# A graph network's last stage: three small jobs moved from VectorE to ScalarE, and the two best gates taken from the logits

## The chip, the cores and the metric

One Trainium2 chip, one of its cores. The metric is the time on the device in microseconds (us). A difference of about 0.2% is what a measurement of this kernel can tell from no change.

## What is computed

A graph network of two layers on 6250 nodes with 256 features and 100000 edges sorted by their destination. Each layer adds a graph convolution and a token mixer, and then a small mixture of experts. The change lies in the last of the kernel's stages, which holds the second layer's graph attention (softmax over the edges that arrive at a node, four heads), the end of its mixer, and its experts. Cut to that:

```python
# attention over edges, per head; a node has an edge to itself too
e      = leaky_relu(a_src[src] + a_dst[dst], 0.2)
e_max  = segment_max(e, dst)
ex     = exp(e - e_max[dst])
out    = segment_sum(ex * h[src], dst) / segment_sum(ex, dst) + bias

# experts: softmax over four logits, the two best, softmax over these two
gates      = softmax(x @ gW + gb)
topv, topi = top_k(gates, 2)
topw       = softmax(topv)
out        = shared(x) + sum(topw * experts(x)[topi])
```

## The kernel before

The nodes stand in 49 tiles of 128. The edges of a tile are gathered in 18 steps of 128: `layer1_outputs` has them in `messages` (three buffers of 128 x 18 x 268), each row a source's 256 features and then its four attention logits, where later the four exponentials stand, as `sums` multiplies 260 columns at a time. All loops over tiles are written out.

The order of work is written by hand. `turns` goes through turns -1 to 52, and in each through a string of items `name@late`; an item does tile (turn - late). Each engine has a string of its own (DVE_ORDER for VectorE, ACT_ORDER for ScalarE, PE_ORDER for TensorE), and the engines meet only by semaphores, so each runs its instructions strictly in that order. SP has one of its own for plain loads and stores. GpSimd (the POOL queue) issues the 18 gathers of the next tile (L1819), and between its first five and its other thirteen stands `roots`: it bounds four sums (`bounded`, L1828), takes their power -0.5 (L1830) and makes two factors from them (L1832, L1833). Where the profile shows `roots` behind all 18 gathers, it has waited for ScalarE's squares (L1897) there.

VectorE in a turn: `build` (the one-hot matrix spread_h, L1979), `exponents` (L2028 to L2039: the edge's logit minus its node's maximum, bounded by 0, into z), `finish` (L2053 to L2064: divides the sums), `scan` (L1987: running maximum along the edges), `norm` (L2090, waits for `roots`), `tangent` (L2069), `scale` (L2047 and L2048, in two halves: features times exponential, and the exponentials copied into columns 256 to 259), `last_of_run` (L1991 to L1996: three bf16 parts of the maxima, its casts are L1664, L1668 and L1672 of the helper `split_bf16`), `gate_1` (L2108 to L2112), `sum_up` (L2073 to L2086), `gate_2` (L2116 to L2125), `node_max` (L2003 to L2022: among others the mark L2006, which puts -1e30 where a node has no edge in a step), `gate_3` (L2129 to L2138), `weigh` (L2142, L2144), `attend` (L2095 to L2104), `outputs` (L2150).

TensorE: `scores`, `residual`, `turn_run` (L2198), `st0`, `st1`, `st2` (L2192, 6 transposes each), `turned` (L2257), `layer_1` (L2265, L2270, L2273), `pick` (L2204, waits for last_of_run), `sums` (L2221, 36 matmuls, waits for scale), `layer_2` (L2279, L2281), `lift0`, `fetch`, `turn_weighed`, `outputs`, `turn_mixed`, `lift1`.

ScalarE around the change: `expand` (L1849), `rows` (L1853), `exps` (L1871), `st0` (L1858), `elu` (L1875, L1877), `xf_turned` (L1925), `st1`, `scale`, `square4`, `tanh`, `layer_1`, `st2`, `gates` (L1937), `picks` (L1863), `relu`, `ratios` (L1941). `exps` is one activation over 76 columns: 72 of the edges, four of the nodes' own.

The gates: gate_1 makes the logits' negated maximum, ScalarE the exponentials and their sum, gate_2 the reciprocal of the sum, the products, the eight largest (`max`), the gap between the two best for ScalarE, and their places (`max_index`).

Of the kernel before, what the change touches and what calls it, by code (L numbers as in the profile page):

```python
# [20 lines left out]
ALU = mybir.AluOpType  # L21
ACT = mybir.ActivationFunctionType
AX = mybir.AxisListType

P = 128
N = 6250
D = 256
# [1647 lines left out]
def layer1_outputs(nc, g):  # L1675


    with ExitStack() as ctx:
# [16 lines left out]
        own_den = sb("e_ownden", [P, 4])  # L1695
        fetched, fetched_sum = sb("e_fetched", [P, STEPS, 24]), sb("e_fetchedsum", [P, STEPS, 8])
        z = sb("e_z", [P, S4 + 4])
        ex = sb("e_ex", [P, 2, S4 + 4])
        agg, den = sb("e_agg", [P, D]), sb("e_den", [P, 4])
        b_gat = sb("e_bgat", [P, D])  # L1700
        gat_neg, gat = sb("e_gatneg", [P, D]), sb("e_gat", [P, D])
# [19 lines left out]
        g_w, g_b = sb("e_gw", [P, 2, 4]), sb("e_gb", [P, 4])  # L1721
        hid_s, hid_x, hid_s2 = sb("e_hids", [P, 2, P]), sb("e_hidx", [P, 4, P]), sb("e_hids2", [P, P])
        hid_x2, hid_x2t = sb("e_hidx2", [P, D]), sb("e_hidx2t", [P, 2, P])
        gate, gate_e, gate_m, gate_s = sb("e_gate", [P, 8]), sb("e_gatee", [P, 4]), sb("e_gatem", [P, 1]), sb("e_gates", [P, 1])
        top, best, best_f, gap, ratio, share = sb("e_top", [P, 8]), sb("e_best", [P, 8], U32), sb("e_bestf", [P, 8]), sb("e_gap", [P, 1]), sb("e_ratio", [P, 1]), sb("e_share", [P, 2])
        weight, second, weight_t = sb("e_weightx", [P, 5]), sb("e_second", [P, 4]), sb("e_weightt", [5, P])
        result = sb("e_result", [P, 2, D])
# [117 lines left out]
        def _(act):  # L1845
# [14 lines left out]

            def picks(t):
                act.wait_ge(s["picked_done"], t + 1)
                act.copy(picked[:, :, :], row_ps[:, 0:STEPS * 13].rearrange("p (j n) -> p j n", j=STEPS)).then_inc(s["picked_ready"], 1)  # L1863

            def fetches(t):
                act.wait_ge(s["fetched_done"], t + 1)
# [1 line left out]

            def exps(t):
                act.wait_ge(s["z_ready"], t + 1)  # L1870
                act.activation(ex[:, t % 2, :], z[:, :], ACT.Exp).then_inc(s["ex_ready"], 1)  # L1871

            def elu(t):
                act.wait_ge(s["agg_ready"], t + 1)
# [59 lines left out]

            def gates(t):
                act.wait_ge(s["gate_max"], t + 1)
                act.activation(gate_e[:, :], gate[:, 0:4], ACT.Exp, bias=gate_m[:, :], accum_out=gate_s[:, :]).then_inc(s["gate_exp"], 1)  # L1937

            def ratios(t):
# [23 lines left out]
        def _(dve):  # L1963
# [35 lines left out]
            def node_max(t):  # L1999

                dve.wait_ge(own_in[t % 4], uses(t, 4))
                a_dst = g.a_dst[:, t, :]
                dve.tensor_copy(per_node[:, 0:4], a_dst)  # L2003
                dve.wait_ge(s["picked_ready"], t + 1)
                dve.tensor_tensor(picked_sum[:, :, :], picked[:, :, 0:4], picked[:, :, 4:8], ALU.add)
                dve.tensor_scalar(absent[:, :, :], picked[:, :, 12:13], -1.0, BIG, ALU.add, ALU.mult)  # L2006
                dve.drain()
                dve.tensor_tensor(picked_sum[:, :, :], picked_sum[:, :, :], picked[:, :, 8:12], ALU.add)
                dve.drain()
                dve.tensor_tensor(picked_sum[:, :, :], picked_sum[:, :, :], absent[:, :, :].broadcast_to([P, STEPS, 4]), ALU.add)  # L2010
                dve.drain()
                dve.tensor_reduce(top_src[:, :], picked_sum[:, :, :].rearrange("p j h -> p h j"), AX.X, ALU.max)
                dve.drain()
                dve.tensor_tensor(top_src[:, :], top_src[:, :], a_dst, ALU.add)
                dve.drain()
                dve.scalar_tensor_tensor(top_src[:, :], top_src[:, :], 0.2, top_src[:, :], ALU.mult, ALU.max)
                dve.drain()
                dve.tensor_tensor(per_node[:, 4:8], top_src[:, :], own[:, t % 4, D + 4:D + 8], ALU.max)
                dve.drain()
                dve.tensor_tensor(z[:, S4:S4 + 4], own[:, t % 4, D + 4:D + 8], per_node[:, 4:8], ALU.subtract)  # L2020
                split_bf16(dve, [node_h[:, k, :] for k in range(3)], per_node[:, :], node_rest[:, :])
                dve.drain()  # L2022
                dve.sem_inc(s["nodeh_ready"], 1)

            def exponents(t):
                mine = score[:, t % 2, :, :]
                dve.wait_ge(s["fetched_ready"], t + 1)
                dve.tensor_tensor(fetched_sum[:, :, :], fetched[:, :, 0:8], fetched[:, :, 8:16], ALU.add)  # L2028
                dve.drain()
                dve.tensor_tensor(fetched_sum[:, :, :], fetched_sum[:, :, :], fetched[:, :, 16:24], ALU.add)  # L2030
                dve.drain()
                dve.tensor_tensor(mine, mine, fetched_sum[:, :, 0:4], ALU.add)
                dve.drain()
                dve.scalar_tensor_tensor(mine, mine, 0.2, mine, ALU.mult, ALU.max)
                dve.drain()
                dve.tensor_tensor(mine, mine, fetched_sum[:, :, 4:8], ALU.subtract)
                dve.drain()

                dve.tensor_scalar(z[:, 0:S4], mine.rearrange("p j h -> p (j h)"), 0.0, None, ALU.min).then_inc(s["z_ready"], 1)  # L2039

            def scale(t):
                dve.wait_ge(s["ex_ready"], t + 1)
                for half in range(2):
                    part = slice(half * HALF, half * HALF + HALF)
                    e = ex[:, t % 2, half * HALF * 4:(half + 1) * HALF * 4]
                    features = messages[:, t % 3, part, 0:D].rearrange("p j (h n) -> p j h n", h=4)
                    dve.tensor_tensor(features, features, e.rearrange("p (j h) -> p j h", h=4).unsqueeze(3).broadcast_to([P, HALF, 4, 64]), ALU.mult)  # L2047
                    dve.tensor_copy(messages[:, t % 3, part, D:D + 4], e.rearrange("p (j h) -> p j h", h=4)).then_inc(s["scaled"], 1)  # L2048

            def finish(t):  # L2050
                mine = own[:, t % 4, :]
                own_ex = ex[:, t % 2, S4:S4 + 4]
                dve.tensor_tensor(heads(mine[:, 0:D]), heads(mine[:, 0:D]), wide(own_ex, 64), ALU.mult)  # L2053
                dve.tensor_tensor(own_den[:, :], mine[:, D + 8:D + 12], own_ex, ALU.mult)
                dve.drain()
# [50 lines left out]
            def gate_1(t):  # L2106
                dve.wait_ge(s["gates_done"], t + 1)
                dve.tensor_tensor(gate[:, 0:4], fetch_ps[:, 440:444], g_b[:, :], ALU.add)  # L2108
                dve.drain()
                dve.tensor_reduce(gate_m[:, :], gate[:, 0:4], AX.X, ALU.max)  # L2110
                dve.drain()
                dve.tensor_scalar(gate_m[:, :], gate_m[:, :], -1.0, None, ALU.mult).then_inc(s["gate_max"], 1)  # L2112

            def gate_2(t):
                dve.wait_ge(s["gate_exp"], t + 1)
                dve.reciprocal(gate_s[:, :], gate_s[:, :])  # L2116
                dve.drain()
                dve.tensor_scalar(gate[:, 0:4], gate_e[:, :], gate_s[:, :], None, ALU.mult)
                dve.drain()
                dve.max(top[:, :], gate[:, :])  # L2120
                dve.drain()
                dve.tensor_tensor(gap[:, :], top[:, 1:2], top[:, 0:1], ALU.subtract).then_inc(s["gap_ready"], 1)
                dve.max_index(best[:, :], top[:, :], gate[:, :])
                dve.drain()
                dve.tensor_copy(best_f[:, :], best[:, :])  # L2125

            def gate_3(t):
                dve.wait_ge(s["ratio_ready"], t + 1)
# [20 lines left out]
                    dve.wait_ge(result_out[t % 2], 16 * (t // 2))  # L2149
                dve.tensor_tensor(result[:, t % 2, :], rows(t), f_ps[1][:, 0:D], ALU.add).then_inc(s["result_ready"], 1)  # L2150

            dve.memset(gate[:, :], -1.0)
            dve.memset(weight[:, 4:5], 1.0)
            dve.memset(root_in[:, :, :], 1.0)
            dve.memset(tiny[:, :], 1e-15)
            dve.wait_ge(s["weights"], LOADS)
            ma, va = g.bn_mv[:, :, 0], g.bn_mv[:, :, 1]
            dve.tensor_tensor(bn_t[:, :], ma, ma, ALU.mult)
# [248 lines left out]
```

## Time and profile before

| | us |
|---|---|
| median of 3 runs | 4195.46 |
| lowest, highest | 4192.41, 4197.46 |
| the profiled execution | 4195.51 |
| its span, first to last instruction | 4193.8 |

The profile's page shows for each engine the time in which it executed something. PE is TensorE, PEld its weight loads, DVE VectorE, ACT ScalarE, POOL GpSimd. The mean granted clock of TensorE over the span is 0.866 of full speed. The last stage takes the span from about 2400 us to its end. In a timeline's row stand start, duration, engine, line, operation, output and inputs, shapes, count, and in brackets how long the engine had been idle and what ended that. In a row of waits stand the waiting instruction, what released it, and the total time, the number and the longest of these waits.

### The profile page before, as it was taken

The numbers are of one execution on the slowest core, as the hardware profiler recorded it, in microseconds if no ns is written. First come the engines' busy times: TensorE is split into PE (matmuls) and PEld (weight loads), VectorE is DVE, ScalarE is ACT, GpSimd is POOL, SyncE is SP. The second block draws the span as 40 slices with busy tenths as digits, with TensorE's granted clock in tenths as the row PEclk, the third lists the DMA queues.
The fourth block names the chain that finished last, engine by engine and source line by source line (L and its number), as shares of the span: only waits on it lengthen the run. The fifth ranks groups of instructions, "written<-read, shape, count | busy, mean of one in ns | idle before, by whom it ended". The sixth has DMA issues, their size and how long they took to land. (4 is left out here: it accounts for less than half of the span.)

```text
span 4193.8 us, 60524 instructions
## 1 busy us (share of the span) xinstructions
PE 3220.7 (77%) x18623; PEld 2774.6 (66%) x18623; DVE 2568.7 (61%) x7144; ACT 1727.7 (41%) x4514; POOL 2238.8 (53%) x2269
## 2 busy tenths in 40 slices
PE   0269979889888778999468457777778877778877
PEld 0147668778777667888457446666666666666665
DVE  6445455656666561000576468877878888778775
ACT  0035534444444232333123245555555555555553
POOL 2167777777777402222440276666666666666660
PEclk9989989999999869999789768888887888888777
DMA  4153344444444316777344533333333333333330
GB/s 137 46 185 100 109 120 129 126 130 124 126 128 134 84 52 210 232 234 229 108 142 131 145 96 92 93 94 94 93 94 94 93 91 94 94 91 93 92 88 13
DMA packets 320777, 488.39 MB, mean 116 GB/s; under 512 B 55600, under 2 KB 242187, under 8 KB 320459
## 3 DMA queue, kind: packets, MB, share of 16 engines
q0 software_dynamic: 94752, 264.28, 22.7%
q1 hardware_dynamic: 225707, 220.27, 16.5%
q8 instruction: 151, 2.47, 0.3%
q14 instruction: 167, 1.37, 0.1%
HBM read 398.73 MB, written 85.63 MB: 115 GB/s over the span
## 5 line engine op out<-in xcount | busy, mean ns | idle before, releaser
L1819 POOL DMA_INDIRECT e_messages<-att_table,e_src x882 | 986.9, 1119 | 293.0 <-issue 293.0
L761 POOL DMA_INDIRECT b_messages<-sup_table,e_src x882 | 891.2, 1010 | 275.0 <-issue 267.7
L962 PE MATMUL b_agg<-b_messages,b_spread 128*128 128x256 f32 x1764 | 433.1, 396 | 84.0 <-DMA b_messages<-sup_table,e_src 84.0
L962 PEld LDWEIGHTS b_agg<-b_messages,b_spread 128*128 128x128 f32 x1764 | 336.3, 198 | 136.0 <-issue 90.2
L2221 PE MATMUL e_aggps<-e_messages,e_spread 128*128 128x260 f32 x1764 | 402.7, 387 | 0.0
L2221 PEld LDWEIGHTS e_aggps<-e_messages,e_spread 128*128 128x128 f32 x1764 | 334.1, 192 | 49.8
L1330 POOL DMA_INDIRECT d_rows<-xe_table,slot_token x112 | 105.8, 945 | 410.3 <-PE d_turn L1370 260.4
L772 ACT ACTIVATE b_spread<-b_mask,e_weight 128x128 f32<-128x128 bf16 x882 | 267.4, 391 | 126.2 <-PE b_agg L962 124.4
L1359 DVE TENSOR_TENSOR d_y<-d_down,d_w 128x512 f32<-128x512 f32 x56 | 38.8, 692 | 388.1 <-PE d_down L1391 388.1
L2047 DVE TENSOR_TENSOR e_messages<-e_messages,e_ex 128x2304 f32<-128x2304 f32 x98 | 251.5, 2566 | 0.0
L1391 PE MATMUL d_down<-d_w,d_hidden 128*128 128x256 f32 x896 | 202.5, 379 | 0.0
L1041 PEld LDWEIGHTS b_q<-b_h1t,b_w 128*128 128x128 f32 x1568 | 195.8, 203 | 3.9
L806 ACT ACTIVATE b_hidden<-b_q,b_b 128x128 f32<-128x128 f32 x392 | 112.1, 368 | 206.4 <-PE b_q L1041 206.4
L1041 PE MATMUL b_q<-b_h1t,b_w 128*128 128x128 f32 x1568 | 194.4, 285 | 0.0
L1828 POOL TENSOR_SCALAR e_bounded<-e_rootin 128x4 f32<-128x4 f32 x52 | 13.8, 264 | 330.4 <-ACT e_squares L1897 278.4
L1023 PE MATMUL b_down<-b_w,b_hidden 128*128 128x256 f32 x784 | 182.3, 386 | 1.6 <-ACT b_hidden L806 1.6
L1391 PEld LDWEIGHTS d_down<-d_w,d_hidden 128*128 128x128 f32 x896 | 166.0, 190 | 20.3
L2242 PE MATMUL e_f<-ident,e_mixed 128*128 128x128 f32 x196 | 50.0, 404 | 156.6 <-DVE e_mixed L2104 156.6
L2095 DVE RECIPROCAL e_divisor<-e_divisor 128x512 f32<-128x512 f32 x49 | 164.0, 3347 | 0.4
L1023 PEld LDWEIGHTS b_down<-b_w,b_hidden 128*128 128x128 f32 x784 | 144.9, 190 | 25.3 <-ACT b_hidden L806 2.2
L2273 PE MATMUL e_f<-e_xft,e_xw 128*128 128x128 f32 x784 | 156.9, 385 | 0.0
L2273 PEld LDWEIGHTS e_f<-e_xft,e_xw 128*128 128x128 f32 x784 | 155.7, 303 | 0.0
(442 smaller groups left out, 7499.0 us busy)
## 6 DMA issues: line engine op xcount, KB each, us to landing
d_w<-L_ffn_down SPq DMA_DIRECT2D x56, 640.0 KB, 5.3
d_w<-L_ffn_up SPq DMA_DIRECT2D x56, 514.0 KB, 4.2
conv<-c_conv SPq DMA_DIRECT2D x49, 384.0 KB, 2.8
e_conv<-conv SPq DMA_DIRECT2D x49, 384.0 KB, 3.6
y_table<-d_y SPq DMA_DIRECT2D x56, 256.0 KB, 2.2
b_messages<-sup_table,e_src POOLq DMA_INDIRECT x882, 2.8
e_messages<-att_table,e_src POOLq DMA_INDIRECT x882
att_table<-c_table SPq DMA_DIRECT2D x49, 134.0 KB, 2.0
```

The lines of the kernel that those rows point to most:

```text
L761: pool.indirect_dma_start(messages[:, q % MSG, j, :], None, g.sup_table[:, :], bass.IndirectOffsetOnAxis(ap=g.e_src[:, e:e + 1], axis=0)). ...
L772: last = act.activation(spread[:, q % SPR, j, :], mask[:, q % MSK, j, :], ACT.Copy, scale=g.e_weight[:, e:e + 1])
L806: last = act.activation(hidden[:, o, :], up_ps[u][:, c * P:(c + 1) * P], ACT.Relu, bias=b_1[:, o:o + 1])
L962: last = pe.matmul(agg_ps[t % 2][:, 0:D], spread[:, q % SPR, c % HALF, :], messages[:, q % MSG, c % HALF, :], start=j == 0, stop=j == STEP ...
L1023: pe.matmul(down_ps[:, 0:D], hidden[:, o, :], w_2[:, o, :], start=o == 0, stop=False)
L1041: last = pe.matmul(up_ps[u][:, (o % 4) * P:(o % 4 + 1) * P], w_1[:, c, o * P:(o + 1) * P], h1_t[:, c, :], start=c == 0, stop=c == 1)
L1391: last = pe.matmul(down_ps[i % 2][:, r * D:(r + 1) * D], hidden[:, i % 2, c, r * P:(r + 1) * P], w_2[:, i % WB, c * D:(c + 1) * D], start= ...
L1819: pool.indirect_dma_start(messages[:, t % 3, j, :], None, g.att_table[:, :], bass.IndirectOffsetOnAxis(ap=g.e_src[:, t * STEPS + j:t * STE ...
L2047: dve.tensor_tensor(features, features, e.rearrange("p (j h) -> p j h", h=4).unsqueeze(3).broadcast_to([P, HALF, 4, 64]), ALU.mult)
L2095: dve.reciprocal(divisor[:, :, :], divisor[:, :, :])
L2221: last = pe.matmul(agg_ps[:, 0:D + 4], spread[:, j, :], messages[:, t % 3, j, 0:D + 4], start=j == 0, stop=j == STEPS - 1)
L2273: last = pe.matmul(f_ps[0][:, e * P:(e + 1) * P], x_w1[:, e, c, :], xf_t[:, c, :], start=c == 0, stop=c == 1)
```

## The change

The exponentials of the edges are written by ScalarE straight into `messages`, and the copies of VectorE go. The bound of the exponent is a relu of the negated difference on ScalarE, ahead of the exponential. The mark for absent steps is made by ScalarE while it copies the picked values. The two best gates are looked for among the logits, in gate_1; the gap between the two gates is (exp(second - best) - 1) / sum, for which ScalarE makes one more exponential. VectorE's exponents wait for the exponentials of the turn before, as z is now written twice.

```diff
@@ layer1_outputs, ScalarE @@
             def picks(t):
                 act.wait_ge(s["picked_done"], t + 1)
-                act.copy(picked[:, :, :], row_ps[:, 0:STEPS * 13].rearrange("p (j n) -> p j n", j=STEPS)).then_inc(s["picked_ready"], 1)
+                found = row_ps[:, 0:STEPS * 13].rearrange("p (j n) -> p j n", j=STEPS)
+                act.activation(absent[:, :, :], found[:, :, 12:13], ACT.Identity, bias=big[:, :], scale=BIG)
+                act.copy(picked[:, :, :], found).then_inc(s["picked_ready"], 1)
...
             def exps(t):
                 act.wait_ge(s["z_ready"], t + 1)
-                act.activation(ex[:, t % 2, :], z[:, :], ACT.Exp).then_inc(s["ex_ready"], 1)
+                act.activation(z[:, :], z[:, :], ACT.Relu, scale=-1.0)
+                act.drain()
+                act.activation(messages[:, t % 3, :, D:D + 4], z[:, 0:S4].rearrange("p (j h) -> p j h", h=4), ACT.Exp, scale=-1.0)
+                act.activation(ex_own[:, t % 2, :], z[:, S4:S4 + 4], ACT.Exp, scale=-1.0).then_inc(s["ex_ready"], 1)
...
             def gates(t):
                 act.wait_ge(s["gate_max"], t + 1)
+                act.activation(gate_2nd[:, :], top[:, 1:2], ACT.Exp, bias=gate_m[:, :])
                 act.activation(gate_e[:, :], gate[:, 0:4], ACT.Exp, bias=gate_m[:, :], accum_out=gate_s[:, :]).then_inc(s["gate_exp"], 1)
@@ VectorE @@
@@ node_max @@
-                dve.tensor_scalar(absent[:, :, :], picked[:, :, 12:13], -1.0, BIG, ALU.add, ALU.mult)
@@ exponents @@
-                dve.tensor_tensor(mine, mine, fetched_sum[:, :, 4:8], ALU.subtract)
-                dve.drain()
-
-                dve.tensor_scalar(z[:, 0:S4], mine.rearrange("p j h -> p (j h)"), 0.0, None, ALU.min).then_inc(s["z_ready"], 1)
+                dve.wait_ge(s["ex_ready"], t)
+                dve.tensor_tensor(z[:, 0:S4].rearrange("p (j h) -> p j h", h=4), mine, fetched_sum[:, :, 4:8], ALU.subtract).then_inc(s["z_ready"], 1)
@@ scale @@
-                    dve.tensor_tensor(features, features, e.rearrange("p (j h) -> p j h", h=4).unsqueeze(3).broadcast_to([P, HALF, 4, 64]), ALU.mult)
-                    dve.tensor_copy(messages[:, t % 3, part, D:D + 4], e.rearrange("p (j h) -> p j h", h=4)).then_inc(s["scaled"], 1)
+                    dve.tensor_tensor(features, features, messages[:, t % 3, part, D:D + 4].unsqueeze(3).broadcast_to([P, HALF, 4, 64]), ALU.mult).then_inc(s["scaled"], 1)
@@ gate_1 @@
-                dve.tensor_reduce(gate_m[:, :], gate[:, 0:4], AX.X, ALU.max)
-                dve.drain()
-                dve.tensor_scalar(gate_m[:, :], gate_m[:, :], -1.0, None, ALU.mult).then_inc(s["gate_max"], 1)
+                dve.max(top[:, :], gate[:, :])
+                dve.drain()
+                dve.tensor_scalar(gate_m[:, :], top[:, 0:1], -1.0, None, ALU.mult).then_inc(s["gate_max"], 1)
+                dve.max_index(best[:, :], top[:, :], gate[:, :])
@@ gate_2 @@
                 dve.reciprocal(gate_s[:, :], gate_s[:, :])
                 dve.drain()
-                dve.tensor_scalar(gate[:, 0:4], gate_e[:, :], gate_s[:, :], None, ALU.mult)
-                dve.drain()
-                dve.max(top[:, :], gate[:, :])
-                dve.drain()
-                dve.tensor_tensor(gap[:, :], top[:, 1:2], top[:, 0:1], ALU.subtract).then_inc(s["gap_ready"], 1)
-                dve.max_index(best[:, :], top[:, :], gate[:, :])
-                dve.drain()
                 dve.tensor_copy(best_f[:, :], best[:, :])
+                dve.tensor_scalar(gap[:, :], gate_2nd[:, :], -1.0, gate_s[:, :], ALU.add, ALU.mult).then_inc(s["gap_ready"], 1)
@@ ahead of the turns @@
-            dve.memset(gate[:, :], -1.0)
+            dve.memset(gate[:, :], -BIG)
+            dve.memset(big[:, :], -BIG)
```

`finish` takes the nodes' own exponentials from `ex_own`, a new tensor of two buffers, in place of the last four columns of `ex`, which is gone.

## Rows read from the trace of the kernel before

**Rows 1.** The page: busy time, share of the span, instructions, of each engine.
```profile
...
PE 3220.7 (77%) x18623; PEld 2774.6 (66%) x18623; DVE 2568.7 (61%) x7144; ACT 1727.7 (41%) x4514; POOL 2238.8 (53%) x2269
...
```
**Rows 2.** Windows: stretch, length, busy of each engine, clock, DMA share, GB/s.
```profile
...
3500.00:4000.00 500.00, 396.06 (x2478) 338.48 (x2475) 400.10 (x1067) 265.51 (x620) 306.01 (x311) 0.81 0.33 92
...
```
**Rows 3.** Waits, 2505 to 4134 us: who for whom, total us, times, longest.
```profile
...
DVE e_hidx L2142 <- PE e_f L2281: 23.8, 40, 1.2
...
PE e_rowps L2204 <- DVEq L1996: 11.7, 26, 0.9
...
```
**Rows 4.** Timeline of one turn, VectorE, 3109 to 3146 us.
```profile
...
3109.78 0.41 DVE L2090 TENSOR_SCALAR e_xf<-e_xrows,e_mv,e_root 128x256 f32<-128x256 f32 x1 [1.32 <-POOLq L1834]
...
3113.03 0.18 DVE L2048 COPY e_messages<-e_ex 128x36 f32<-128x36 f32 x1
3113.12 2.54 DVE L2047 TENSOR_TENSOR e_messages<-e_messages,e_ex 128x2304 f32<-128x2304 f32 x1
...
3116.06 0.47 DVE L1664 CAST e_runh<-e_runlast 128x72 bf16<-128x72 f32 x1
...
3117.51 0.27 DVE L1672 CAST e_runh<-e_rest 128x72 bf16<-128x72 f32 x1
...
3127.87 0.42 DVE L2142 TENSOR_TENSOR e_hidx<-e_f,e_xb 128x256 f32<-128x256 f32 x1 [0.45 <-PE e_f L2281]
...
3134.28 0.69 DVE L2104 TENSOR_TENSOR e_mixed<-e_mixed,e_divisor 128x512 f32<-128x512 f32 x1
...
3139.59 0.20 DVE L2039 TENSOR_SCALAR e_z<-e_score 128x72 f32<-128x72 f32 x1
...
3141.57 0.42 DVE L2064 TENSOR_TENSOR e_agg<-e_agg,e_bgat 128x256 f32<-128x256 f32 x1
...
3145.13 0.41 DVE L2090 TENSOR_SCALAR e_xf<-e_xrows,e_mv,e_root 128x256 f32<-128x256 f32 x1 [1.03 <-POOLq L1834]
...
```
**Rows 5.** Timeline of the same turn, TensorE.
```profile
...
3116.51 0.50 PE L2192 MATMUL e_st<-e_identh,e_spreadh 128*128 128x128 bf16 x6
3117.96 0.60 PE L2204 MATMUL e_rowps<-e_runh,e_spreadh 128*128 128x13 bf16 x18 [0.95 <-DVEq L1996]
3118.41 8.14 PE L2221 MATMUL e_aggps<-e_messages,e_spread 128*128 128x260 f32 x36
...
```
**Rows 6.** Timeline of the turn of 3038.16, TensorE.
```profile
...
3046.93 0.65 PE L2204 MATMUL e_rowps<-e_runh,e_spreadh 128*128 128x13 bf16 x18
...
```
**Rows 7.** Timeline of the last turn, VectorE, start of gate_2 and of gate_3.
```profile
...
4182.88 0.16 DVE L2116 RECIPROCAL e_gates<-e_gates 128x1 f32<-128x1 f32 x1 [6.20 <-ACT e_gatee L1937]
...
4184.12 0.15 DVE L2129 TENSOR_SCALAR e_share<-e_ratio 128x1 f32<-128x1 f32 x1
...
```
**Rows 8.** Groups by line, VectorE, 2505 to 4134 us.
```profile
...
L2006 DVE TENSOR_SCALAR e_absent<-e_picked 128x18 f32<-128x18 f32 x46 | 10.3, 223 | 0.0
...
```
**Rows 9.** Timeline of the turn of 3109.78, GpSimd.
```profile
...
3114.24 2.25 POOL L1819 DMA_INDIRECT e_messages<-att_table,e_src  x1 [0.30 <-issue]
...
3141.47 0.25 POOL L1828 TENSOR_SCALAR e_bounded<-e_rootin 128x4 f32<-128x4 f32 x1 [5.68 <-ACT e_squares L1897]
...
```
**Rows 10.** Timelines of the turns of 2754.42 and 2789.47, VectorE and GpSimd.
```profile
...
2758.86 2.26 POOL L1819 DMA_INDIRECT e_messages<-att_table,e_src  x1 [0.30 <-issue]
...
2760.69 0.22 DVE L1664 CAST e_runh<-e_runlast 128x72 bf16<-128x72 f32 x1
...
2821.54 0.42 DVE L2064 TENSOR_TENSOR e_agg<-e_agg,e_bgat 128x256 f32<-128x256 f32 x1
...
2821.73 0.33 POOL L1828 TENSOR_SCALAR e_bounded<-e_rootin 128x4 f32<-128x4 f32 x1 [5.96 <-ACT e_squares L1897]
...
```
**Rows 11.** Timeline of the turn of 3109.78, ScalarE.
```profile
...
3118.91 0.35 ACT L1937 ACTIVATE e_gatee<-e_gate,e_gatem 128x4 f32<-128x4 f32 x1
...
3143.55 0.26 ACT L1871 ACTIVATE e_ex<-e_z 128x76 f32<-128x76 f32 x1
3144.81 0.80 ACT L1858 COPY e_spreadt<-e_st 128x768 bf16<-128x768 bf16 x1 [1.00 <-PE e_st L2192]
...
```

More of the change, by code:

```diff
@@ L1697, in layer1_outputs @@
         z = sb("e_z", [P, S4 + 4])
-        ex = sb("e_ex", [P, 2, S4 + 4])
+        ex_own = sb("e_exown", [P, 2, 4])
+        big = sb("e_big", [P, 1])
         agg, den = sb("e_agg", [P, D]), sb("e_den", [P, 4])
@@ L1723, in layer1_outputs @@
         hid_x2, hid_x2t = sb("e_hidx2", [P, D]), sb("e_hidx2t", [P, 2, P])
-        gate, gate_e, gate_m, gate_s = sb("e_gate", [P, 8]), sb("e_gatee", [P, 4]), sb("e_gatem", [P, 1]), sb("e_gates", [P, 1])
+        gate_2nd, gate, gate_e, gate_m, gate_s = sb("e_gate2nd", [P, 1]), sb("e_gate", [P, 8]), sb("e_gatee", [P, 4]), sb("e_gatem", [P, 1]), sb("e_gates", [P, 1])
         top, best, best_f, gap, ratio, share = sb("e_top", [P, 8]), sb("e_best", [P, 8], U32), sb("e_bestf", [P, 8]), sb("e_gap", [P, 1]), sb("e_ratio", [P, 1]), sb("e_share", [P, 2])
@@ L2044, in scale @@
                     part = slice(half * HALF, half * HALF + HALF)
-                    e = ex[:, t % 2, half * HALF * 4:(half + 1) * HALF * 4]
                     features = messages[:, t % 3, part, 0:D].rearrange("p j (h n) -> p j h n", h=4)
-                    dve.tensor_tensor(features, features, e.rearrange("p (j h) -> p j h", h=4).unsqueeze(3).broadcast_to([P, HALF, 4, 64]), ALU.mult)
-                    dve.tensor_copy(messages[:, t % 3, part, D:D + 4], e.rearrange("p (j h) -> p j h", h=4)).then_inc(s["scaled"], 1)
+                    dve.tensor_tensor(features, features, messages[:, t % 3, part, D:D + 4].unsqueeze(3).broadcast_to([P, HALF, 4, 64]), ALU.mult).then_inc(s["scaled"], 1)
             def finish(t):
                 mine = own[:, t % 4, :]
-                own_ex = ex[:, t % 2, S4:S4 + 4]
+                own_ex = ex_own[:, t % 2, :]
                 dve.tensor_tensor(heads(mine[:, 0:D]), heads(mine[:, 0:D]), wide(own_ex, 64), ALU.mult)
```

## The prediction

> **What bounds the kernel now.** The page first: TensorE 77%, VectorE 61%, ScalarE 41%, GpSimd 53% [rows 1]. Those are averages over all stages; the change touches only the last one, which begins about 2400 us into the span and has 49 turns of some 35.4 us. The windows show it: in 3500 to 4000 VectorE and TensorE are each busy 80% of the time [rows 2]. Two engines at 80% mean that one waits for the other, so the next view is the waits [rows 3]. VectorE waits for TensorE at `weigh` (L2142) in 40 of 46 turns, and TensorE waits for VectorE at `pick` (L2204, after L1996) in 26.
>
> The timeline of one turn gives the cycle [rows 4]. VectorE starts `norm` at 3109.78 and again at 3145.13, 35.35 us later. I count from `norm`:
> - VectorE: `tangent`, the two halves of `scale`, `last_of_run`. Its last cast (L1672) ends at 8.00.
> - TensorE [rows 5]: st2 (L2192) is over at 7.2, it is idle 0.95, starts `pick` at 8.18 when VectorE's three bf16 parts are there, then the 36 matmuls of `sums` (8.14 us), then `layer_2`. That ends near 18.05.
> - VectorE meanwhile does gate_1, sum_up, gate_2, node_max, gate_3 and is through 0.45 us too early: it waits for `layer_2`, and starts `weigh` at 18.09. `attend` (L2104) ends at 25.19.
> - From there 10.16 us to the next `norm`, through ScalarE (squares), TensorE (lift) and GpSimd (roots). VectorE's outputs, build, exponents, finish and scan lie beside this and end earlier.
>
> So VectorE sets the end from `norm` to `pick` and from `weigh` to `attend`; between `pick` and `weigh` TensorE does, and after `attend` the other three. In 20 of 46 turns not even the first holds: TensorE's layer_1 ran at the lower clock and `pick` starts without any wait (the turn of 3038.16 is one [rows 6]).
>
> **The change, part by part.**
>
> *gate_1, gate_2 (product, second max, drains go; the gap becomes one operation; the index search moves up) and the absent mark.* In the last turn, where nothing hides gate_2, it takes 4182.88 to 4184.12, 1.24 us [rows 7]. What stays of it is the reciprocal with its drain (0.23), the cast (about 0.08 from start to start) and the gap, some 0.4: minus 0.8, of which 0.15 returns in gate_1 with the search. The absent mark (0.22 long, mostly beside the sum before it [rows 8]) gives 0.07. Together 0.7 us per turn, all of it between `pick` and `weigh`. Cover: `sums` on TensorE. VectorE will wait 1.2 us where it waited 0.5. I count nothing but the few turns in which VectorE came last, by some 0.08 each: minus 0.5 us in all.
>
> *scale: the two small copies go.* From the first copy's start to the second half's start is 0.09 us (3113.03 to 3113.12 [rows 4]); two copies give 0.19. This lies ahead of `pick`, so it counts wherever TensorE waits there. It moves something else too. The cast L1664 takes 0.47 in this turn and ends at 3116.53, just after a gather on GpSimd that ended at 3116.49; that gather had taken 2.25, ending 0.83 after VectorE's second half (3115.66) [rows 4, 9]. In the turn of 2754.42 the same cast took 0.22, with its gather ending 0.21 after the cast did [rows 10]. So the end of a gather seems to hold a cast that is not done 0.2 to 0.25 us before it, and here the cast misses by a few hundredths. Without the copies the cast starts 0.19 earlier and the gather, tied to the second half, ends only 0.10 earlier: the cast would be done 0.31 ahead of the gather's end. I take it as free. Bounds: held, it gains 0.10; free, 0.19 + 0.25 + 0.05 (the last cast, 0.27 long, sits in the next hold) = 0.49. I take 0.49, since the geometry moves to the free side of a turn that was free. It counts up to what TensorE waited: the 26 waits hold 11.7 us [rows 3], ten of them are longer than 0.49 (up to 0.95), and capped there the sum is 9.6. Minus 9.6 us (held: minus 2.6).
>
> The Trainium skill (SBUF — State Buffer, Who interferes with whom) says that copies and casts in a 2-port mode take the port pair that VectorE shares with GpSimd, and that whoever comes first keeps it for the whole instruction; by that the rows above are this lock, and the sum would be the same.
>
> *exponents: the minimum goes.* L2039 took 0.20 and a drain [rows 4]; all that follows it in the turn's tail (finish, then scan) starts 0.27 earlier. The new wait for ex_ready of the turn before is long satisfied, and queues nothing. No gain: scan waits for ScalarE's rows, `norm` for GpSimd's roots. But it may cost. `bounded` on GpSimd starts at 3141.47, and takes 0.25 [rows 9]. VectorE's L2064 starts at 3141.57, after it. Moved by 0.27 it runs 3141.30 to 3141.72, over `bounded`'s start. Where that happened before, in the turn of 2789, `bounded` took 0.33 and ended 0.10 after L2064 [rows 10], and the root behind it was as much later. So here it would end at 3141.82, not 3141.72: 0.10 later, straight on the way to `norm`. Bounds: 0 and 0.10; I take 0.10, as the row has the same two instructions. 46 turns give plus 4.6 us.
>
> The same page of the Trainium skill (SBUF — State Buffer, Who interferes with whom) says that a VectorE instruction with two SBUF inputs contends with a GpSimd instruction that reads SBUF, and its section on the two sides measures a block until VectorE's end plus about 115 ns. By that estimate the term is 46 x 0.115 = 5.3 us.
>
> *ScalarE: exps.* One activation of 0.26 becomes three and a drain: relu and exp of about 0.26, four columns about 0.19, overlapping by some 0.09: plus 0.45. It ends at 3144.25. Behind it waits st0's copy (L1858), idle for 1.00 until TensorE's transposes at 3144.81 [rows 11]; `scale` needs ex only after the next `norm`, 3145.13 and later. Hidden. The other side is 0.35 for each, as the gates' exp takes over four columns [rows 11], without any overlap: 1.1 us, ending 3144.7, hidden too. ScalarE's extra activations in gates and picks (0.2 each; the gates' exp starts at 3118.91 [rows 11]) lie beside sum_up, which VectorE does before gate_2 and node_max. No DMA is added or moved; GpSimd's gathers may be held once more by the two halves, now back to back (up to 2.4 us), against 5.68 idle before `bounded` [rows 9]. SP's queue is untouched.
>
> *Start and end.* The first three turns are paced by gathers: nothing. In the last two turns gate_2 is open, but ScalarE has one more activation before it and the ratio comes after it: minus 0.5 us in all.
>
> **Sum:** -0.5 - 9.6 + 4.6 - 0.5 = -6.0. Against the profiled execution (4195.51 us, a span of 4193.8 and 1.7 around it; the median of the runs is 4195.46) that is 4189.5.
>
> **The rivals.**
> 1. `bounded` is not held (GpSimd slips in, or L2064 starts before it clearly). For: it is hundredths. Against: rows 10. -10.6: about 4185.
> 2. The cast stays held. For: only 0.06 of margin. Then -2.6 and the rest: +1.0, about 4196.5.
> 3. All removed VectorE time counts, 1.1 us x 46 = 51 us: about 4145. For: VectorE is as busy as TensorE, and without a pause for most of the turn. Against: 40 waits at `weigh`.
> 4. Slower: exps on ScalarE, with its outputs 268 columns apart, takes over 1.25 us. From there each 0.1 goes through st0, elu and the turned rows into layer_1 and `pick`, where it also undoes the 9.6. With three activations of 0.48, nearly double today's, and a drain of 0.08 it is 1.52 - 1.26 = 0.26 late, x 49 = 12.7, plus 4.6, minus 1: 4212. Against: the present one takes 0.26, and strides have no row that makes them dear.
>
> One thing moves all: TensorE's clock changes between its two levels within a turn, at times not tied to the turn, so another length of turn means another set of late turns. Late ones cost 0.6 us; three more or fewer make 2 us.
>
> **How the numbers follow.** Forecast 0.55, rivals 0.20, 0.17, 0.03, 0.05. About 0.2% (8.4 us) is what a measurement of this kernel can tell from no change. Faster by more: rival 3, most of rival 1, a fifth of the forecast by the clock's 2 us: 0.30. Slower by more: rival 4 and a rest, 0.06. Within: 0.64. Range: from rival 1 with 2 to 3 us of clock (4182) to rival 2 with the same (4198).
>
> **What would show it.** Right: L2142's wait for L2281 grows to about 1.2 us in nearly all turns; L1664 takes 0.22, and L1672 ends 7.5 after `norm`; L2204 waits in fewer and shorter cases; `bounded` takes 0.35; from attend's end to `norm` is 10.27; st0's copy still waits for TensorE, 0.5 us. Wrong: L1664 at 0.47 with `bounded` at 0.25, an idle TensorE at `pick` as before, st0's copy without a wait, or halves of `scale` longer than 2.6 us.

## The result, and the profile after

The changed kernel takes 4178.83 us (median of 6, 4176.83 to 4180.27), the kernel before 4193.81 over the 6 runs beside it: a ratio of 0.9963 (0.9951 to 0.9976). Forecast was 4189.5, in a range from 4182 to 4198, with "within 0.2%" as the likeliest case. The gain is 15.0 us, and clear of noise.

Part of the distance to the forecast is the level it was counted from. The three runs shown had a median of 4195.46; the 24 runs of the kernel before beside the first experiments have one of 4190.9. Stages in which nothing was changed contribute to this. In the two profiled executions the last stage's first root is made at 2404.97 and at 2401.34, in the kernel before and in the changed one:

```profile
...
2404.97 0.25 POOL L1828 TENSOR_SCALAR e_bounded<-e_rootin 128x4 f32<-128x4 f32 x1 [7.27 <-ACT e_squares L1897]
```
```profile
...
2401.34 0.25 POOL L1829 TENSOR_SCALAR e_bounded<-e_rootin 128x4 f32<-128x4 f32 x1 [6.03 <-ACT e_squares L1903]
...
```

So 3.6 us of the 16.3 between the spans lie ahead of the stage. In the profiles of the experiments below it varies as much (2399.8 in e5, 2405.2 in e6), whatever was changed in the stage. The stage itself became 12.7 us shorter: 1.2 up to its first `norm`, 11.2 in the 45 turns from there (1598.8 to 1587.6), 0.3 behind. Forecast for it was 6.0. Below, "the 45 turns" are always these, from the stage's first `norm` to its 46th. Each kernel has one profile, and whole runs of one kernel lie 3 to 13 us apart, so a difference of 1 or 2 us between two such sums is weak evidence.

The page of the changed kernel:

```profile
span 4177.5 us, 60280 instructions
...
PE 3227.6 (77%) x18623; PEld 2783.2 (67%) x18623; DVE 2509.4 (60%) x6851; ACT 1762.4 (42%) x4710; POOL 2294.1 (55%) x2269
...
```

VectorE has 59 us less, ScalarE 35 more, and GpSimd 55 more, since its gathers are held longer. The waits, 2505 to 4110 us (who for whom, total, times, longest):

```profile
...
DVE e_hidx L2139 <- PE e_f L2279: 62.3, 46, 2.0
...
PE e_rowps L2202 <- DVEq L2003: 3.5, 14, 0.6
...
```

L2139 is `weigh`, L2202 is `pick`. VectorE waits for `layer_2` 62 us where it waited 24, in all turns; TensorE waits for VectorE at `pick` 3.5 us where it waited 11.7 [rows 3]. One turn on VectorE:

```profile
...
3454.25 0.41 DVE L2092 TENSOR_SCALAR e_xf<-e_xrows,e_mv,e_root 128x256 f32<-128x256 f32 x1 [1.13 <-POOLq L1835]
...
3454.97 5.06 DVE L2050 TENSOR_TENSOR e_messages<-e_messages 128x2304 f32<-128x2304 f32 x2
...
3460.33 0.22 DVE L1664 CAST e_runh<-e_runlast 128x72 bf16<-128x72 f32 x1
...
3461.52 0.22 DVE L1672 CAST e_runh<-e_rest 128x72 bf16<-128x72 f32 x1
...
3471.83 0.42 DVE L2139 TENSOR_TENSOR e_hidx<-e_f,e_xb 128x256 f32<-128x256 f32 x1 [1.43 <-PE e_f L2279]
...
3478.24 0.69 DVE L2106 TENSOR_TENSOR e_mixed<-e_mixed,e_divisor 128x512 f32<-128x512 f32 x1
...
3485.25 0.43 DVE L2066 TENSOR_TENSOR e_agg<-e_agg,e_bgat 128x256 f32<-128x256 f32 x1
...
3489.19 0.41 DVE L2092 TENSOR_SCALAR e_xf<-e_xrows,e_mv,e_root 128x256 f32<-128x256 f32 x1 [1.12 <-POOLq L1835]
...
```

Read against [rows 4]: the two halves follow each other without a copy (the row holds both). The first cast takes 0.22 in place of 0.47, the last ends 7.49 after `norm` in place of 8.00, `weigh` waits 1.43, and the turn has 34.94 us in place of 35.35. GpSimd in the same turn:

```profile
...
3458.69 2.17 POOL L1820 DMA_INDIRECT e_messages<-att_table,e_src  x1 [0.30 <-issue]
3461.16 0.95 POOL L1820 DMA_INDIRECT e_messages<-att_table,e_src  x1 [0.30 <-issue]
...
3485.43 0.34 POOL L1829 TENSOR_SCALAR e_bounded<-e_rootin 128x4 f32<-128x4 f32 x1 [2.88 <-ACT e_squares L1903]
...
```

The third gather ends at 3460.86, 6.61 after `norm`; it ended at 6.71 [rows 9]. The cast is over 0.31 ahead of that, as the prediction worked out. The next gather runs from 3461.16 to 3462.11, and the last cast starts and ends within it unhindered, for it is done 0.37 before the gather's end. And `bounded` (L1829) takes 0.34, ending 0.09 after the addition of `finish` (3485.25 + 0.43), in place of 0.25: the delay that was forecast. ScalarE:

```profile
...
3487.51 0.27 ACT L1874 ACTIVATE e_z<-e_z 128x76 f32<-128x76 f32 x1
3487.85 0.26 ACT L1876 ACTIVATE e_messages<-e_z 128x72 f32<-128x72 f32 x1
3488.02 0.19 ACT L1877 ACTIVATE e_exown<-e_z 128x4 f32<-128x4 f32 x1
3488.96 0.80 ACT L1859 COPY e_spreadt<-e_st 128x768 bf16<-128x768 bf16 x1 [0.76 <-PE e_st L2190]
...
```

The exponentials' three activations take 0.70 from start to end, against 0.26, and st0's copy still waits 0.76 for TensorE. TensorE in this turn, and then in the turn of 3524.03:

```profile
...
3461.58 0.50 PE L2190 MATMUL e_st<-e_identh,e_spreadh 128*128 128x128 bf16 x6
3461.92 0.60 PE L2202 MATMUL e_rowps<-e_runh,e_spreadh 128*128 128x13 bf16 x18
3462.37 8.14 PE L2219 MATMUL e_aggps<-e_messages,e_spread 128*128 128x260 f32 x36
...
```
```profile
...
3532.16 0.80 PE L2190 MATMUL e_st<-e_identh,e_spreadh 128*128 128x128 bf16 x6
3532.80 0.60 PE L2202 MATMUL e_rowps<-e_runh,e_spreadh 128*128 128x13 bf16 x18
...
```

In the first `pick` starts 7.67 after `norm`, in the other 8.77: there TensorE was at the lower clock all through layer_1. The windows show it (stretch, length, busy times, clock, DMA share, GB/s), 4 to 8 us after the `norm` of either:

```profile
...
3458.25:3462.25 4.00, 4.00 (x39) 3.99 (x38) 3.44 (x10) 1.98 (x7) 3.25 (x3) 0.64 0.25 69
3528.03:3532.03 4.00, 4.00 (x21) 4.00 (x20) 3.44 (x10) 1.53 (x5) 3.25 (x3) 0.50 0.26 69
...
```

### The profile page after: what moved, and what is told of

It reads as the page before. It is cut to its first block and busy times, and to the rows that moved or that the text cites. A ratio compares the mean times of both kernels' runs of the same rounds, so it can differ in the third digit from the quotient of the medians.

```text
span 4177.5 us, 60280 instructions
## 1 busy us (share of the span) xinstructions
PE 3227.6 (77%) x18623; PEld 2783.2 (67%) x18623; DVE 2509.4 (60%) x6851; ACT 1762.4 (42%) x4710; POOL 2294.1 (55%) x2269
## 5 line engine op out<-in xcount | busy, mean ns | idle before, releaser
L1820 POOL DMA_INDIRECT e_messages<-att_table,e_src x882 | 1039.8, 1179 | 293.1 <-issue 293.1
L2050 DVE TENSOR_TENSOR e_messages<-e_messages 128x2304 f32<-128x2304 f32 x98 | 247.7, 2566 | 0.0
L1829 POOL TENSOR_SCALAR e_bounded<-e_rootin 128x4 f32<-128x4 f32 x52 | 16.8, 324 | 259.9 <-ACT e_squares L1903 207.8
L1655 PEld LDWEIGHTS c_conv<-c_pairt,c_wconv 128*128 128x128 f32 x1176 | 150.2, 204 | 4.6
```

Of the source, the lines that this page charges most:

```text
L1655: last = pe.matmul(out, w_conv[:, c, o * P:(o + 1) * P], pair_t[:, b, 2 + c, :], start=c == 0, stop=c == 1)
L1820: pool.indirect_dma_start(messages[:, t % 3, j, :], None, g.att_table[:, :], bass.IndirectOffsetOnAxis(ap=g.e_src[:, t * STEPS + j:t * STE ...
L2050: dve.tensor_tensor(features, features, messages[:, t % 3, part, D:D + 4].unsqueeze(3).broadcast_to([P, HALF, 4, 64]), ALU.mult).then_inc( ...
```

## The experiments

Each was timed in five rounds beside the kernel before.

**e1: the copies alone.**

```diff
-                act.activation(ex[:, t % 2, :], z[:, :], ACT.Exp).then_inc(s["ex_ready"], 1)
+                act.activation(messages[:, t % 3, :, D:D + 4], z[:, 0:S4].rearrange("p (j h) -> p j h", h=4), ACT.Exp)
+                act.activation(ex_own[:, t % 2, :], z[:, S4:S4 + 4], ACT.Exp).then_inc(s["ex_ready"], 1)
...
-                    dve.tensor_copy(messages[:, t % 3, part, D:D + 4], e.rearrange("p (j h) -> p j h", h=4)).then_inc(s["scaled"], 1)
```

> Of the change only this: ScalarE writes the exponentials into the messages (two activations in place of one), VectorE's two copies go. Theory (VectorE's casts ahead of pick are freed from the gathers' hold, and this is where the time came from): the cast of the first part takes 0.22 in place of 0.47, the last cast ends 7.5 after norm in place of 8.0, pick starts 7.66 after norm in two turns of three, bounded stays at 0.24 to 0.25 and attend's end to norm at 10.17. 45 turns: minus 14 to 15 us against the kernel before, some 4178. Rival A (the clock's pattern was luck of this turn length): casts the same, but only the 9.6 us of the prediction, 4183 to 4185. Rival B (the gates' part carries the gain): at most 3 us, 4191 or more.

4178.14 us, 0.9969 (0.9957 to 0.9981). The 45 turns take 1587.1 us in its profile, those of the changed kernel 1587.6: this part alone carries the gain. The cast of the first part, by groups over 2505 to 4110 us, takes 218 ns on average:

```profile
...
L1664 DVE CAST e_runh<-e_runlast 128x72 bf16<-128x72 f32 x46 | 10.0, 218 | 3.4
...
```

The two small copies cost VectorE 0.19 a turn, and taking them away gave 0.26 a turn over 45 turns, as `pick` starts 0.5 earlier where TensorE is in time. On average over the 45 turns it starts at 8.06 after `norm`, where it had started at 8.30: 10.6 us.

**e2: the minimum alone.**

```diff
-                act.activation(ex[:, t % 2, :], z[:, :], ACT.Exp).then_inc(s["ex_ready"], 1)
+                act.activation(z[:, :], z[:, :], ACT.Relu, scale=-1.0)
+                act.drain()
+                act.activation(ex[:, t % 2, :], z[:, :], ACT.Exp, scale=-1.0).then_inc(s["ex_ready"], 1)
...
-                dve.tensor_scalar(z[:, 0:S4], mine.rearrange("p j h -> p (j h)"), 0.0, None, ALU.min).then_inc(s["z_ready"], 1)
```

> Of the change only this: the bound of the exponent on ScalarE (relu, drain, exp into ex), VectorE's minimum goes. Theory: slower. bounded is held by L2064's instruction in nearly all turns (0.34 in place of 0.25), attend's end to norm is 10.27 in place of 10.17, 4.6 us over 46 turns: 4197 to 4199. Rival A (the hold is made up for elsewhere in the turn): no change, 4194. Rival B (VectorE's 0.28 per turn counts): 14 us less, 4180.

4193.05 us, 1.0008 (0.9999 to 1.0017): not told apart from no change by the time, though on the slow side, and short of the 4197 to 4199 that were expected. The trace tells it. `bounded` on GpSimd in the kernel before, in e2 and in the changed kernel:

```profile
...
L1828 POOL TENSOR_SCALAR e_bounded<-e_rootin 128x4 f32<-128x4 f32 x45 | 11.9, 265 | 271.2 <-ACT e_squares L1897 271.2
...
```
```profile
...
L1828 POOL TENSOR_SCALAR e_bounded<-e_rootin 128x4 f32<-128x4 f32 x45 | 15.0, 332 | 265.5 <-ACT e_squares L1899 265.5
...
```
```profile
...
L1829 POOL TENSOR_SCALAR e_bounded<-e_rootin 128x4 f32<-128x4 f32 x45 | 15.1, 336 | 201.7 <-ACT e_squares L1903 201.7
...
```

265 ns against 332 and 336: less work on VectorE made an instruction of another engine longer, by 3.1 us over 45 turns. From `attend`'s end to `norm` a turn takes 10.25 on average against 10.18, 2.9 us in 45 turns, but 1.2 of that come back in the rest of the turn: the 45 turns take 1600.5 us, 1.7 more than before. Rival B is out; rival A is not excluded by the time.

**e3: the gates and the absent mark alone** (the hunks of `picks`, `gates`, `node_max`, `gate_1`, `gate_2` and the two memsets).

> Of the change only this: the gates' part and the absent mark. Theory: VectorE waits for layer_2 at weigh about 1.2 us in place of 0.5, and the time stays: minus 0.5 to 1.5 us, 4192.5 to 4193.5. Rival (VectorE's time counts after all, as TensorE's wait moves with it): 0.7 us a turn, minus 34, 4160; or half of it, 4177.

4191.5 us, 0.9999 (0.999 to 1.0008). VectorE's wait for `layer_2` grows to 51.5 us:

```profile
...
DVE e_hidx L2140 <- PE e_f L2280: 51.5, 45, 1.7
...
```

Of the 0.7 us that VectorE saved in each turn it waits for nearly all. The 45 turns take 1597.0 us, 1.8 fewer than before. This is the largest part of the change by lines, and it is worth next to nothing here.

**e4: all but the minimum.**

```diff
-                act.activation(z[:, :], z[:, :], ACT.Relu, scale=-1.0)
-                act.drain()
...
-                dve.wait_ge(s["ex_ready"], t)
+                dve.tensor_tensor(mine, mine, fetched_sum[:, :, 4:8], ALU.subtract)
+                dve.drain()
+                dve.tensor_scalar(z[:, 0:S4], mine.rearrange("p j h -> p (j h)"), 0.0, None, ALU.min).then_inc(s["z_ready"], 1)
```

> The changed kernel with VectorE's minimum put back and ScalarE's relu taken out. Theory: bounded is not held any more (0.24, 10.17 to norm), 0.10 in 45 turns: 4.5 us faster than the changed kernel, 4174 to 4175. Rival A (the shorter turn falls on another pattern of TensorE's clock): anything between 4170 and 4180, with the number of turns in which pick comes late not 14 of 43. Rival B (removed VectorE time counts everywhere): 0.28 more per turn, 4192.

4178.28 us (4174.38 to 4180.45), 0.997 (0.9959 to 0.9981). The median does not show the 4.5 us that were expected. `bounded` is back at 260 ns:

```profile
...
L1829 POOL TENSOR_SCALAR e_bounded<-e_rootin 128x4 f32<-128x4 f32 x45 | 11.7, 260 | 218.7 <-ACT e_squares L1901 218.7
...
```

From `attend`'s end to `norm` a turn takes 10.18 on average against 10.26, 3.8 us in 45 turns. But `pick` starts 0.02 later on average, which takes 1 us back, and another 1 us goes between `pick` and `attend`'s end: the 45 turns take 1585.8 us, 1.8 fewer than with the minimum moved. So the minimum's move costs some 2 us by these sums, not 4.6. That the late turns fall differently (rival A) accounts for the first of the two losses; the second is not explained.

**e5 and e6: one copy put back, in two places.** Both do the same work on VectorE, on top of the changed kernel; `h` is 0 in e5 (between the halves) and 1 in e6 (behind the second, ahead of last_of_run).

```diff
                     dve.tensor_tensor(features, features, messages[:, t % 3, part, D:D + 4].unsqueeze(3).broadcast_to([P, HALF, 4, 64]), ALU.mult).then_inc(s["scaled"], 1)
+                    if half == h:
+                        dve.tensor_copy(spare[:, :, :], messages[:, t % 3, part, D:D + 4])
```

> The changed kernel with one copy of VectorE put back between the two halves of scale (36 columns, into a tensor that nobody reads). Theory (a gather's last quarter of a microsecond holds a cast, and the gather's end hangs on the second half's end): the second half and the gather both come 0.10 later, the cast ends 0.3 ahead of the gather's end and stays free: 0.22, last cast at 7.59 after norm, pick at 7.76. About 2 to 3 us slower than the changed kernel, 4181. Rival (any copy on VectorE beside the gathers brings the hold back): cast 0.47, last cast at 8.0, pick 8.17 at best, 4190 or more.

> The same copy put back behind the second half, ahead of last_of_run: the same VectorE work as with the copy between the halves. Theory: now the cast comes 0.10 later and the gather does not, so the cast would end 0.21 ahead of the gather's end and is held in most turns: 0.37 to 0.47, last cast at 7.89 after norm, pick at 8.06. 10 us slower than the changed kernel, 4189 and so 8 us slower than the copy between. Rival (only the amount of VectorE work counts): equal to the copy between, 4181, cast 0.22.

4179.39 us (0.997, 0.9959 to 0.9981) and 4189.47 us (0.9996, 0.9987 to 1.0005). The 45 turns take 1589.0 and 1595.9 us, those of the changed kernel 1587.6: the same copy costs 1.4 us in one place and 8.3 in the other, most of the 11.2 that the change had gained there. (Of the 10.1 between the two medians this accounts for 6.9; in the two profiles another 5.4 lie ahead of the stage, at the 2399.8 and 2405.2 named above.) The cast in e5 and in e6:

```profile
...
L1664 DVE CAST e_runh<-e_runlast 128x72 bf16<-128x72 f32 x46 | 10.0, 217 | 3.7 <-issue 0.4
...
```
```profile
...
L1664 DVE CAST e_runh<-e_runlast 128x72 bf16<-128x72 f32 x46 | 18.9, 410 | 3.7 <-issue 0.4
...
```

217 and 410 ns on average. In e6 the cast, at its usual 0.22, would be done 0.20 to 0.22 before the gather's end in most turns, and it is held (0.47) in 35 of 45 (with 0.21 left, as in the free turn of [rows 10], both happen); `pick` starts at 8.18 on average. In e5 it is done 0.30 or more before that end in all turns but one (there it would end 0.05 behind the gather, and is as short), and is never held; `pick` starts at 7.76 where TensorE is in time, at 8.04 on average. The rival (only the amount counts) is out. This is the experiment that makes the hold a shown cause: the cast must be done about a quarter of a microsecond before the gather ends.

The Trainium skill (SBUF — State Buffer, Who interferes with whom) says that a copy or cast in a 2-port mode and a GpSimd instruction exclude each other, the first keeping the port pair for its whole instruction. By that rule the casts are held, and the runs agree. But not for the whole gather: the last cast above ran inside one. Where page and trace differ, the trace decides. The same section says that a VectorE instruction with two SBUF inputs contends with a GpSimd instruction that reads SBUF; `bounded` agrees, with 0.33 us where the addition of `finish` runs beside it, and 0.25 elsewhere.

**e7: last_of_run ahead of scale**, on top of e4.

```diff
-... tangent@1 scale@1 last_of_run@0 gate_1@3 ...
+... tangent@1 last_of_run@0 scale@1 gate_1@3 ...
```

> The changed kernel without its ScalarE relu (VectorE's minimum is back), and VectorE does last_of_run ahead of scale. Theory: pick waits no longer for VectorE but starts as soon as TensorE is through with st2, at about 7.45 after norm where TensorE is in time and as late as now where not; sums then waits for nothing, as the second half of scale ends at 8.1 and is needed only after 18 matmuls. 0.2 us in two turns of three: 4 to 6 us faster than the changed kernel, 4173 to 4175, and TensorE shows no wait for VectorE at pick. Rival A: the clock's pattern eats it, 4178. Rival B: the second half of scale ends later than the first 18 matmuls, sums pauses: slower, 4185.

4170.82 us (4166.9 to 4172.7), 0.9947 (0.9933 to 0.996): faster than both kernels, and somewhat more than expected. VectorE's last cast now ends 2.55 after `norm`, and `pick` follows st2 with no wait in any turn:

```profile
...
3590.01 0.41 DVE L2092 TENSOR_SCALAR e_xf<-e_xrows,e_mv,e_root 128x256 f32<-128x256 f32 x1 [1.03 <-POOLq L1835]
...
3592.34 0.22 DVE L1672 CAST e_runh<-e_rest 128x72 bf16<-128x72 f32 x1
...
```
```profile
...
3597.08 0.50 PE L2190 MATMUL e_st<-e_identh,e_spreadh 128*128 128x128 bf16 x6
3597.41 0.60 PE L2202 MATMUL e_rowps<-e_runh,e_spreadh 128*128 128x13 bf16 x18
...
```

After the `norm` of 3590.01 it starts at 7.40, and 0.33 after the start of st2's row, which itself is 0.50 long: in the profile the ends of matmul rows are modelled, and the rows of successive matmuls overlap. At the higher clock it is 0.33 or 0.34 in every turn of this kernel. The 45 turns take 1577.8 us, against 1585.8 in e4.

**e8: a shorter layer_1.** TensorE leaves out the first layer of two of the four experts.

```diff
-                for e in range(4):
+                for e in range(2):
                     for c in range(2):
                         last = pe.matmul(f_ps[0][:, e * P:(e + 1) * P], x_w1[:, e, c, :], xf_t[:, c, :], start=c == 0, stop=c == 1)
```

> The changed kernel, but TensorE leaves out the first layer of two of the four experts (8 of 16 matmuls of that line), so that it is in time for pick even at the lower clock. Output differs. Theory (what the changed kernel still loses against its shortest turn is TensorE coming late at the lower clock, 0.35 a turn): pick at 7.66 in all turns, turns of 34.94 throughout, 45 turns in 1572: 15 us less than the changed kernel, 4163. Rival (late turns have another cause): pick late in one turn of three as before, 4176 to 4178.

A miss for both: 4206.85 us, 1.0035 (1.0021 to 1.0048), slower with less work. `pick` does start at 7.66 in all but a few turns, and TensorE waits for it in all of them:

```profile
...
PE e_rowps L2202 <- DVEq L2003: 40.3, 45, 1.6
...
```

But the 36 matmuls behind it take 8.14 in 20 of the 45 turns and 9.7 to 10.2 in the other 25, and turns of 34.93 and some 36.8 mostly alternate:

```profile
...
3012.50 0.63 PE L2202 MATMUL e_rowps<-e_runh,e_spreadh 128*128 128x13 bf16 x18 [0.49 <-DVEq L2003]
3012.98 10.05 PE L2219 MATMUL e_aggps<-e_messages,e_spread 128*128 128x260 f32 x36
...
3049.59 0.60 PE L2202 MATMUL e_rowps<-e_runh,e_spreadh 128*128 128x13 bf16 x18 [1.10 <-DVEq L2003]
3050.04 8.14 PE L2219 MATMUL e_aggps<-e_messages,e_spread 128*128 128x260 f32 x36
...
```

The windows of the two, layer_1 and then `sums`, show where the clock rises:

```profile
...
3008.00:3012.00 4.00, 4.00 (x22) 3.68 (x21) 3.70 (x8) 2.93 (x9) 3.39 (x3) 0.50 0.14 35
3013.00:3015.00 2.00, 2.00 (x10) 1.61 (x8) 1.77 (x8) 2.00 (x9) 1.70 (x2) 0.50 0.41 105
3017.00:3019.00 2.00, 2.00 (x11) 1.74 (x10) 1.21 (x7) 0.01 (x1) 1.63 (x2) 1.00 0.50 135
3045.00:3049.00 4.00, 3.48 (x22) 3.30 (x22) 3.70 (x8) 3.27 (x10) 3.39 (x3) 0.68 0.14 38
3049.00:3051.00 2.00, 1.41 (x22) 1.33 (x23) 1.59 (x9) 2.00 (x9) 1.70 (x2) 1.00 0.46 122
...
```

In the slow turn TensorE is at the lower level when its pause of 0.49 comes, and stays there until about 3017, four us into `sums`. In the fast one it had risen within layer_1, and the longer pause of 1.10 did not lower it. The other turns agree: in the microsecond that ends 0.5 before `pick`, the granted clock is 0.5 in 24 of the 25 slow turns, and 0.99 or 1.00 in all 20 fast ones. So it is not the length of the pause that counts but, in all turns but one, whether the rise came before it. Both theories had taken the clock's pattern as given.

**e9: last_of_run ahead of scale, and nothing of the change.** The diff is e7's line, on the kernel before.

> The kernel before with nothing of the change, but VectorE does last_of_run ahead of scale. Theory (the change gained only through pick no longer waiting for VectorE's last cast, and nothing else in it is on the path): with this order pick waits for no VectorE work, so the copies, the gates and the minimum are all covered: within 3 us of the changed kernel in this order, 4169 to 4174, with pick's mean at 7.8 after norm. Rival (removed VectorE work has a value of its own): 4180 or more.

4176.62 us (4173.96 to 4179.92), 0.9965 (0.9953 to 0.9977): one item moved in a string gives what the whole change gave. But the kernel is not within 3 us of e7, it is 5.8 above, so the theory holds in one half only. `pick`'s mean is 7.85, in e7 7.79. The 45 turns take 1585.4 us, 7.6 more than in e7: 2.6 up to `pick`, 2.7 from there to `weigh`, 2.7 from `attend`'s end to `norm`, less 0.4 between `weigh` and `attend`'s end. The middle part has a row, as VectorE is now at times the later one:

```profile
...
DVE e_hidx L2142 <- PE e_f L2281: 19.0, 29, 1.5
...
```

It waits for `layer_2` in 29 turns, where it does in all in e7. So in this order part of the removed VectorE time counts; the cause of the other two parts was not looked for.

**e10: e7 with the shorter layer_1.**

> The order with last_of_run first, without minimum change, and with TensorE leaving out the first layer of two experts (as in the short layer's run; output differs). There sums ran 10.05 us in place of 8.14 in every second turn, behind an idle stretch of 0.5 to 1.1 us before pick. Theory A (the idle stretch ahead of pick costs the clock in sums): here pick follows st2 without a pause, sums takes 8.14 in all turns, turns of 33.5 to 34.6, 45 turns near 1545, 4138 to 4150. Theory B (less work in the turn costs the clock, wherever the pause is): sums takes about 10 in every second turn again, 45 turns above 1570, 4165 or more.

4137.81 us, 0.9876 (0.986 to 0.9891). The same missing matmuls that cost 28 us in e8 give 33 here, and `sums` stays at 8.14 in 31 turns of 45 (8.16 to 8.76 in the others):

```profile
...
3024.57 0.60 PE L2202 MATMUL e_rowps<-e_runh,e_spreadh 128*128 128x13 bf16 x18
3025.02 8.14 PE L2219 MATMUL e_aggps<-e_messages,e_spread 128*128 128x260 f32 x36
...
3058.69 0.60 PE L2202 MATMUL e_rowps<-e_runh,e_spreadh 128*128 128x13 bf16 x18
3059.15 8.14 PE L2219 MATMUL e_aggps<-e_messages,e_spread 128*128 128x260 f32 x36
...
```

Nearer to theory A, as no turn has a `sums` of 10, though theory A had 8.14 in all. The 45 turns take 1549.9 us, 34.4 each; from `attend` to the next `norm` they need 10.69 now, against 10.22 in e7.

## Why the prediction was wrong

The mechanisms it named were seen in the runs, but terms of its sum were off in size, and the range missed the median by 3.2 us. Term by term, in us of the profiles (the parts alone in the 45 turns, start and end in the changed kernel):

| part | forecast | measured |
|---|---|---|
| gates and absent mark | -0.5 | -1.8 (e3) |
| copies | -9.6 | -11.7 (e1) |
| minimum | +4.6 | +1.7 (e2), +1.8 (e4) |
| last two turns | -0.5 | -0.3 |
| ahead of the first `norm` | 0 | -1.2 |
| together | -6.0 | -13.3; all in one kernel -12.7 |

*Held.* The part between `pick` and `weigh` is covered by `sums` but for little (e3). The copies free the cast and bring its last one from 8.00 to 7.49, forecast 7.5, and `pick` with it from 8.17 to 7.67 where TensorE is in time (e1, e5, e6). `bounded` is held and ends 0.09 to 0.10 later (e2). exps on ScalarE stay hidden, with st0's copy waiting 0.76 (forecast 0.5). Rivals 1 to 4 did not come.

*The step that failed* is the cap on the term of the copies: "It counts up to what TensorE waited: the 26 waits hold 11.7 us [rows 3], ten of them are longer than 0.49 (up to 0.95), and capped there the sum is 9.6." In the kernel before `pick` starts on average 8.30 after `norm`, in the changed one 8.00: 0.30 in each of 45 turns, 13.6 us. With the copies alone it is 10.6 (e1). Two things were wrong in the cap.

First, a wait row is shorter than the time for which `pick` was held. Where nothing of VectorE holds it, `pick` starts 0.33 after the start of st2's row of 0.50 (e7). In [rows 5] it starts 1.45 after that row's start, so it was held 1.12, not 0.95. Measured in this way in each of the 45 turns, and capped at 0.49 as before, the waits give 11.9 and the turns without a wait row 0.7: 12.6, not 9.6. That is 3.0 of the 4.0 that the term was short by.

Second, the cap took each turn's readiness of TensorE as given. But that readiness depends on when the clock rises within the turn, and another length of turn moves this. Late turns before were at most 0.6 late, and now 12 of 45 are 0.9 to 1.1 late. Against the 12.6 this gave 1.0 more in the changed kernel and 2.0 less in e1: its sign was not to be foreseen from the rows, and the prediction had allowed 2 us for it.

*The second size* is `bounded`. By its own rows it costs 3.2 us, not 4.6, since it had been held in 6 of the 45 turns before (mean 265 ns, not 250); from `attend`'s end to `norm` the turns became 3.6 longer (10.18 to 10.26), and net it cost 1.7 or 1.8 (e2, e4). In the changed kernel 13.6 less 3.6 is 10.0 of the 11.2 in the 45 turns; the rest of 1.1 or 1.2 lies between `pick` and `attend`'s end.

*The rest.* The start gave 1.2 where nothing was counted; its cause was not tried. And the level: the forecast was counted from 4195.46, while the runs since then put the kernel before at 4190.4 to 4193.8. That is 1.6 to 5.1 us of the 10.7 between forecast and result.

*Not settled.* Why the clock's pattern came out as it did at each length of turn is shown only as far as the experiments go: with pauses ahead of `pick` a `sums` of 9.7 to 10.2 comes up in more than half of the turns (e8), without them in none (e10). e10 differs from e8 in the order and in the minimum, and that the pause is the cause is not separated from these. Whether some length of turn would have been a bad one was not tried.

## What to carry to other kernels

Where two engines hand work to each other in a cycle, ask which waits at each meeting: time taken from an engine that waits at the next one is worth next to nothing (e3), and work moved behind the meeting can be worth as much as work removed (e9). A short instruction beside another engine's long one can cost more than its own length: look for instructions of one line with two durations, and at what ended when the longer ones did. And a cap by today's idle times is not a bound: where the rows of an engine overlap, a wait began before its row says so, and where the clock of the waiting engine depends on the timing itself, other turns become the late ones.

## What the runs showed of the hardware

A VectorE cast of 72 columns takes 0.22 us, but 0.47 in most turns where it would end 0.19 to 0.22 us before the end of a gather on GpSimd, and never where it ends 0.30 before; 0.10 us of shift decides (e5 and e6, 6.9 us in the 45 turns). A tensor-tensor addition on VectorE made a four-column instruction on GpSimd 0.09 us longer (e2). TensorE was slower with less work: e8, without 8 of its matmuls per turn, lost 28 us to the changed kernel, and `sums` took some 1.8 us longer in 25 of 45 turns; in the one shown the granted clock stayed at the lower of its two levels (0.5 of full speed, 1.2 GHz) for the first four us of `sums`. In e10, where no pause precedes `pick`, the same omission gained 33 us on e7. In the profile the row of a group of matmuls can reach 0.17 us past the moment at which the next group may start (0.50 long, the next starting after 0.33, e7), so an idle time read from the rows is too short by that.
